# Unread products into the bank of the next scores, more of them in two units, and an earlier routing and scatter in an attention + mixture-of-experts layer

### What does this kernel compute?

```python
x  = L0_attn_x                         # [4, 1024, 128] f32
xn = layernorm(x)
# attention: 16 heads of 8, causal, softmax over keys, then a projection
q, k, v = split(xn @ w_qkv)
attn = softmax(mask(q @ k.T * 8**-0.5)) @ v
attn = attn @ w_proj + b_proj
# experts: top 2 of 8 for each token
logits = xn @ Wg.T
top, idx = top_k(logits, 2);  w = softmax(top)
h = gelu(xn @ W1[e] + b1[e])           # 128 -> 512
o = h @ W2[e] + b2[e]                  # 512 -> 128
ffn = sum over the two experts of w * o
out = x + attn + ffn
```

### What was edited?

Three things: a warm run of a unit goes into the sc bank of the next pair of scores (or of the next "hidden") and waits for ScalarE's release of that bank, where it went into the next aux bank and waited for that one; aim() is 5200 in units 2 and 3, where it was 4000; the parts "route" 0 to 10 are dealt into steps 0 to 4 of unit 1, and number 11 into step 6. Scatters start at step 5 of unit 1, where it was step 9, and wait only for the places (a new semaphore after part 10), not for part 11.

```diff
-    (1, 0): [("route", 0), ("w1_out", 7), ("route", 1)],
-    (1, 1): [("route", 2)],
-    (1, 2): [("route", 3)],
-    (1, 3): [("route", 4), ("gate",), ("prefix",)],
-    (1, 4): [("route", 5)],
-    (1, 5): [("route", 6), ("route", 7)],
-    (1, 6): [("route", 8)],
-    (1, 7): [("route", 9), ("route", 10)],
-    (1, 8): [("route", 11)],
+    (1, 0): [("route", 0), ("route", 1), ("w1_out", 7)],
+    (1, 1): [("route", 2), ("route", 3), ("route", 4), ("gate",)],
+    (1, 2): [("prefix",), ("route", 5), ("route", 6)],
+    (1, 3): [("route", 7), ("route", 8), ("route", 9)],
+    (1, 4): [("route", 10)],
+    (1, 6): [("route", 11)],
...
-        step = NS * n + s - (NS + 9)
+        step = NS * n + s - (NS + 5)
         if 0 <= step < 20:
             parts.extend([("scatter", 0, 0)] * (TOPK * NT * (step + 1) // 20 - TOPK * NT * step // 20))
...
-    return 2900 if n in GROUP_OF else 3300 if n == UNITS - 1 else 4000
+    return 2900 if n in GROUP_OF else 3300 if n == UNITS - 1 else 5200 if n in SCATTERS else 4000
...
+NEXT_PAIR = {x: next((y for y in SCHED[i:] if y[0] in ("scores", "hidden")), None)
+             for i, x in enumerate(SCHED) if x[0] == "warm" and x[1] >= 0}
...
                     if (t, k) == (0, 0):
-                        pool.wait_ge(slots_ready, 1)
+                        pool.wait_ge(places_ready, 1)
...
-                    unit = NEXT_AUX[part]
-                    if unit:
+                    unit, target = NEXT_AUX[part], NEXT_PAIR.get(part)
+                    if target:
+                        wait(pe, sc_done, PAIRI[target] - 1)
+                        for _ in range(part[3]):
+                            nc.tensor.matmul(pair(target)[:, 0, 0:FILL], wh[:, 0:P], wh[:, 0:FILL], start=True, stop=True)
+                    elif unit:
                         aux_free(unit)
...
-                    link(nc.vector.tensor_copy(posi[:, step - 9, :], pos))
+                    if step == 9:
+                        link(nc.vector.tensor_copy(posi[:, 0, :], pos))
+                    else:
+                        nc.vector.tensor_copy(posi[:, 1, :], pos).then_inc(places_ready, 1)
```

More of the change, by code:

```diff
@@ L495, in layer_kernel @@
         cnt_ready, dlt_ready, ex_ready, slots_ready = sem("cnt_ready"), sem("dlt_ready"), sem("ex_ready"), sem("slots_ready")
+        places_ready = sem("places_ready")
         scattered, reloaded, gathered = sem("scattered"), [sem(f"reloaded{b}") for b in range(B)], [sem(f"gathered{b}") for b in range(B)]
```

### What did one profiled run look like?

The page is one execution under the profiler, slowest core; times in us unless marked ns, Lnnn a source line. Parts: engine busy times, 40 slices in busy tenths (PEclk is TensorE's granted clock), DMA queues, the critical chain, the costliest instruction groups (busy, mean ns, idle before and its releaser), DMA issues.

```text
span 758.6 us, 14444 instructions
## 1 busy us (share of the span) xinstructions
PE 657.5 (87%) x4918; PEld 389.7 (51%) x4918; DVE 524.5 (69%) x1787; ACT 439.7 (58%) x652; POOL 274.1 (36%) x438
## 2 busy tenths in 40 slices
PE   6689877878894789899999998999999998989966
PEld 5545443334442446555565556555565556565423
DVE  4476667777885456767767777667776768677745
ACT  4014563436463466767576757566677767676544
POOL 5812540056777013342413322342414222334401
PEclk9766796879896699999999999998999999999869
DMA  7762580024411557144443526044543526310371
GB/s 167 181 139 85 156 248 4 4 74 154 133 61 51 154 151 214 48 117 146 119 137 95 174 81 176 16 123 135 137 122 99 171 81 202 91 44 22 98 198 57
DMA packets 95570, 88.47 MB, mean 117 GB/s; under 512 B 8560, under 2 KB 82984, under 8 KB 95496
## 3 DMA queue, kind: packets, MB, share of 16 engines
q1 hardware_dynamic: 90600, 77.21, 37.0%
q0 software_dynamic: 4544, 9.35, 3.7%
q10 hardware_dynamic: 352, 0.97, 0.5%
HBM read 49.79 MB, written 21.32 MB: 94 GB/s over the span
## 4 chain that ended last, share of the span: by engine, by line
PE 67%; DVE 16%; ACT 5%; issue 4%; DMA 3%; SPq 2%; POOL 1%; ACTq 1%; DVEq 0%
PE ov L912 19%; PE aux L875 15%; PE aux L973 11%; DVE junk L1112 7%; PE aux L925 4%; PE sc L895 3%; PE sc L829 2%; ACT probs L780 2%; PE aux L930 2%; DVE maxes L1110 2%; PE sc L830 2%; PE sc L831 2%; DMA qT<-mT 2%; PE aux L953 2%; SPq L619 1%
## 5 line engine op out<-in xcount | busy, mean ns | idle before, releaser
L780 ACT ACTIVATE probs<-sc 128x1024 f32<-128x1024 f32 (+1 forms) x320 | 286.5, 941 | 173.9 <-PE sc L895 172.5
L1112 DVE CUSTOM_DVE_ANT_0 junk<-aux,cst 128x512 bf16<-128x512 f32 (+3 forms) x512 | 219.9, 486 | 42.6 <-PE aux L875 39.3
L875 PE MATMUL aux<-kT,qT 32*128 32x512 f32 (+3 forms) x768 | 198.5, 440 | 42.6 <-DVE maxes L1112 13.1
L696 POOL TENSOR_SCALAR_AFFINE_SELECT probs<-probs 128x256 f32<-128x256 f32 x224 | 88.7, 409 | 307.1 <-ACT probs L780 303.4
L1110 DVE TENSOR_REDUCE maxes<-aux 128x1 f32<-128x512 f32 x256 | 163.1, 683 | 21.8 <-PE aux L875 18.6
L912 PE MATMUL ov<-probs,v 128*32 128x512 f32 (+3 forms) x1536 | 175.0, 546 | 0.9 <-POOL probs L696 0.5
L875 PEld LDWEIGHTS aux<-kT,qT 32*128 32x128 f32 x768 | 90.5, 194 | 124.4 <-DVE maxes L1112 35.1
L895 PE MATMUL sc<-qT,kT 32*128 32x512 f32 (+3 forms) x768 | 139.7, 425 | 13.5 <-DMA qT<-mT 11.7
L711 POOL DMA_INDIRECT ys<-ysb,back x78 | 75.6, 969 | 100.3 <-DVE ysb L1160 54.6
L973 PEld LDWEIGHTS aux<-w2all,hid 128*128 128x128 f32 x624 | 79.0, 198 | 41.0 <-DVE maxes L1110 25.1
L973 PE MATMUL aux<-w2all,hid 128*128 128x128 f32 x624 | 91.4, 291 | 0.3 <-DVE kql L1049 0.3
(11 more groups left out here) (121 smaller groups left out, 587.9 us busy)
## 6 DMA issues: line engine op xcount, KB each, us to landing
w1b<-w_scr SPq DMA_DIRECT2D x39, 512.0 KB, 4.2
w2all<-in_L_ffn_W SPq DMA_DIRECT2D x39, 256.0 KB, 3.9
xs<-ysb SPq DMA_DIRECT2D x13, 387.0 KB, 5.2
kT<-kqh SPq DMA_DIRECT2D x32, 128.0 KB, 2.9
w_scr<-w1b SPq DMA_DIRECT2D x8, 512.0 KB, 3.2
qT<-kqh SPq DMA_DIRECT2D x30, 128.0 KB, 2.7
xrow<-in_L_attn_x SPq DMA_DIRECT2D x7, 512.0 KB, 5.8
xsin<-xs SPq DMA_DIRECT2D x6, 516.0 KB
```

Of the source, the lines that this page charges most:

```text
L696: last_ = nc.gpsimd.affine_select(out=block_, in_=block_, compare_op=ALU.is_ge, fill=0.0, base=0, pattern=[[0, 2], [1, P]], channel_multip ...
L780: nc.scalar.activation(probs[:, s % 2, 2 * half:2 * half + 2, 0:cols], pair(part)[:, :, 0:cols], ACT.Exp).then_inc(sc_done, 1)
L875: last_ = nc.tensor.matmul(bank(part)[:, at:at + cols], qT[n % 3][rows, P * i:P * i + P], kT[n % 3][rows, k0:k0 + cols], start=True, stop= ...
L1112: last_ = nc.vector.tensor_tensor_reduce(out=junk[:, AUXI[part] % 3, at:at + cols], in0=src, in1=cmask[:, W - cols:W], scale=1.0, scalar=L ...
```

### How fast was the old version?

| | |
|---|---|
| time, median of 3 | 756.66 us |
| time of the profiled execution | 760.35 us |
| its span | 758.6 us |
| PE (TensorE) busy | 657.5 us, 87% |
| DVE (VectorE) busy | 524.5 us, 69% |
| ACT (ScalarE) busy | 439.7 us, 58% |
| POOL (GpSimd) busy | 274.1 us, 36% |
| mean granted TensorE clock | 0.902 |

### What happened to the run time?

Change in run time: +0.98%.

| | before | after |
|---|---|---|
| time, median of 10 | 756.82 us (754.47 to 760.18) | 764.67 us (759.16 to 766.57) |
| time of the profiled execution | 760.35 us | 761.62 us |
| its span | 758.6 us | 759.9 us |
| PE (TensorE) busy | 657.5 us | 676.0 us |
| DVE (VectorE) busy | 524.5 us | 524.0 us |

The change makes the kernel slower: ratio 1.0098, 95% interval 1.0074 to 1.0122, or 7.85 us by the medians. The profiled execution of before is one of its longer ones and that of after one of its shorter ones, so the two spans differ by 1.3 us only. Sizes are therefore taken from medians, and the traces are used for where the time goes.

What follows compares the result with a forecast made beforehand. The prediction took TensorE and VectorE to share the limit, with a hole on the path from 240 to 260 us. It summed 12 less 3 less 1.5, about 8 us gained, to 748.5 us, range 740 to 757.

Steps and rivals of the forecast that it cites:

- 12 less 3 less 1.5: Whole kernel: 12 us gained by earlier scatters, 3 lost to added products, 1.5 to scatters among masks; about 8 us gained.
- The earlier scatters: Start of unit 4: scatters end some 16 us sooner, so TensorE's wait for the rows mostly goes; 12 us gained.
- 10 us of waiting and 2 us of clock: Hole before unit 4: 10 us gained there, 2 us more because the clock need not climb back.
- Scatters between GpSimd's masks in unit 1: Unit 1, steps 7 to 9: three scatters beside two to four masks, and the values wait; 1 to 2 us lost.
- denser routing: Unit 1: VectorE's work only moves within the unit; about neutral.
- 3 us lost net: Units 2 and 3: added products cost some 21 us over 20 steps, mostly covered; 3 us lost net.
- TensorE's idle fifth: Units 2 and 3: TensorE's idle fifth of 88 us, with a fuller clock, takes most of the products' 21 us.
- a fuller clock: Units 2 and 3: what it gives back, with TensorE's idle time, takes most of the products' 21 us.
- relief from 20.9 us of waits: Ahead of the unread products: 20.9 us of waits for VectorE partly go, counted within the 3 us net loss.
- strongest way to the other side: Units 2 and 3: no room on TensorE, products cost 15 to 20 us, time near 763 us; slower given 0.12.

Runs made afterwards that it cites:

- the early part alone: The kernel before with only the early routing and the scatters begun four steps sooner, old bank and 4000 kept: 744.82 us, 0.9841 of before.

### Why was the prediction wrong?

Forecast were 748.5 us, 8 us gained (its own terms, 12 less 3 less 1.5, make 7.5); measured were 764.67 us, 7.85 us lost. The scatters' gain was right; the added products were mis-sized and the bank was given the wrong sign.

**The earlier scatters: right.** The forecast was 12 us gained, as TensorE no longer waits for the rows read back. The wait measured 12.87 us before and is gone after; with the early routing and scatters alone the kernel took 744.82 us against 757.42 us, 12.6 us gained. The split of the forecast, 10 us of waiting and 2 us of clock, was not measured by itself.

**Scatters between GpSimd's masks in unit 1, 1 to 2 us lost, and denser routing about neutral: nothing left of it by unit 3.** With the early routing and scatters alone unit 2 starts 3.5 us later than before (161.02 against 157.54 us), but unit 3 starts at 197.80 us in both. The masks and the denser routing were not run apart.

**The added products, "3 us lost net": the step that failed first.** It counted 21 us for 60 more products in units 2 and 3 and let TensorE's idle fifth and a fuller clock take most of it. With the added products taken out and all else of the change kept, the kernel took 753.22 us instead of 764.67 us: they cost 11.5 us, of which the traces place 8 us in units 2 and 3. Their gross cost was set too high (ten more busy us in units 2 and 3, not 21: products in a row overlap, as five of them, 0.338 us long each, take 1.14 us together), but their cover was set far too high. TensorE's idle time there fell by only 2 us, as it lies behind waits for other engines and the products stand ahead of the next scores. Units 2 and 3 took 83.1 us instead of 75.0, the clock stayed about level (0.90 with them, 0.89 without), and VectorE waited 17.8 us instead of 10.8 us for products to take maxima of.

**The bank of the next scores, counted as relief from 20.9 us of waits: wrong in sign.** With the bank alone undone the kernel took 754.94 us, 9.7 us less; without the added products the bank costs 8.4 us (753.22 against 744.82 us). The waits ahead of the unread products fell, and the time they had covered moved behind them. Ten units with expert work have a run of five such products. In six of them these used to start 0.86 us later (in four, under 0.2 us later), within a stretch in which TensorE has only thin work, on 32 of its 128 rows; started at once, in the six units they leave about 4 us of it behind them instead of 3.1 us. In these six units the clock was below full in the 8 us from the start of the products in 11 of 12 cases, where it was so in 9 of 24 with the old bank. The mean clock from 280 to 710 us was 0.96 instead of 0.98, about 17 us more at the lower level. With the bank kept and the old wait put back from unit 4 on the time is 748.11 us against 753.22 us without that wait, and the clock 0.98: 5.1 of the 8.4 us, and in these six units the clock was below full in 2 of 6 cases. So it is mainly when they run, not where they write.

The Trainium skill, "TensorE: Matmul & The Clock Gate", Part 1, says that the gate has two states, 1.2 and 2.4 GHz, set by how busy TensorE has been. The trace agrees: the same eight products with the values took 1.93 or 1.07 us. The Trainium skill, same page, section "HAM oscillation — how this bites in real kernels", tells of falls behind long waits for a DMA in which TensorE is idle. Here the clock fell without one: in the 3.09 us up to the fall TensorE was busy 2.53 us, with 32-row products for the most part, and its longest gap was 0.28 us.

**The main cause** of the 7.85 us is thus two losses that outweigh one gain: 12.6 us gained by the scatters, 8.4 us lost by the bank, 11.5 us lost by the added products. These three are differences along one chain of kernels (757.42, 744.82, 753.22, 764.67 us), so that they add up to the time measured is no test (from 757.42 us, the kernel before as it ran beside the experiments, it is 7.25 us). The test is the other order: with the old bank the products cost 10.1 us (754.94 against 744.82 us), and with the products in it the bank costs 9.7 us (764.67 against 754.94 us). The two losses stand by themselves, each within some 1.4 us. The forecast's strongest way to the other side, that the products cost 15 to 20 us in full and the time ends near 763 us, came near the right time by luck: the products cost 11.5 us, and the rest is the bank, which it had as a gain.

Open is why the bank with the old wait is still 3.3 us above the early part alone (748.11 against 744.82 us, with ranges that overlap by 0.2 us; the kernel before, beside the former, was 0.5 us slower too). Units 0 to 3, where the old wait was not put back, hold 0.4 us of it by the start of unit 4 (236.15 against 235.78 us); the rest may lie in the last unit, in the bank itself or in noise, and no run tells. That thin work behind the five products is what lets the clock fall is read from the traces, not changed by itself in a run. The longer stretch also has more idle time (busy 2.53 of 3.09 us up to the fall, where it was 2.73 of 3.13 us in the stretch without one), so whether the few rows, the idle time or the mere length counts is not shown. Nor does the length of the stretch decide alone: in the trace of the kernel with the bank undone from unit 4 on, where the stretches were short, the clock still fell in four of the six units, with a mean of 0.97.

### What carries over to other kernels?

Idle time in the profile of an engine that works in order is not by itself room for more work: here work put ahead of the next scores delayed what VectorE waited for, and only 2 of its 10 us fell into idle time. Products that only hold the clock up are judged by when they run; a wait ahead of them that looks like waste can be what puts them in a good place, as the 0.86 us here, and to judge a change of their place one reads the granted clock of all stretches that have them, not only those that the change is meant for. A change of three parts should be run as three: here the first alone is 1.6% faster and the whole 1% slower.

### What did the hardware show that was not expected?

- 52 products that nobody reads, five to a unit in ten units, are worth 19 us: without them the kernel took 764.0 us instead of 744.82 us, and the clock from 280 to 710 us was 0.92 instead of 0.98.
- The clock fell more often with TensorE 95% busy (407.11 us of 430 us). At 0.98 it was 401.20 us of 430 us, less, so busy time by itself did not tell the two apart. A product at the lower clock also lasts longer, so part of the larger busy time comes from the fall.
- Adding a wait of up to 0.86 us ahead of the unread products of the units from 4 on made the kernel 5.1 us faster (753.22 to 748.11 us, with ranges that overlap by 0.45 us).
- Sixty more unread products in units 2 and 3 left the clock there about where it was (0.90 against 0.91 in the stretches above, 0.90 against 0.89 over the whole units).
